# A mixture-of-experts kernel: a quad combined over three rounds of slots, residual through memory, all its normalisations on ScalarE

**Trace summary.** The page is one execution under the profiler, slowest core; times in us unless marked ns, Lnnn a source line. Parts: engine busy times, 40 slices in busy tenths (PEclk is TensorE's granted clock), DMA queues, the critical chain, the costliest instruction groups (busy, mean ns, idle before and its releaser), DMA issues.

```text
span 592.2 us, 13199 instructions
## 1 busy us (share of the span) xinstructions
PE 467.4 (79%) x3793; PEld 447.0 (75%) x3793; DVE 443.2 (75%) x1816; ACT 342.9 (58%) x986; POOL 385.1 (65%) x364
## 2 busy tenths in 40 slices
PE   0487898999999977987949779999998998988000
PEld 0476898989998877977848779999988887878000
DVE  2554796989898989888766665554598988989664
ACT  1122436464554524344435356777899999999643
POOL 1865565555454466677777777777777777377770
PEclk9988999999999989999868699999999999999655
DMA  8597877787868681416935346666666667575321
GB/s 197 180 285 253 302 221 261 242 275 237 281 214 303 213 289 69 154 52 226 304 107 153 110 122 183 185 182 181 186 163 187 180 177 189 139 189 138 102 67 44
DMA packets 124117, 111.66 MB, mean 189 GB/s; under 512 B 8048, under 2 KB 110736, under 8 KB 123920
## 3 DMA queue, kind: packets, MB, share of 16 engines
q1 hardware_dynamic: 114112, 93.34, 50.8%
q0 software_dynamic: 8192, 16.79, 10.3%
q10 hardware_dynamic: 1744, 0.69, 0.8%
HBM read 65.18 MB, written 37.75 MB: 174 GB/s over the span
## 4 chain that ended last, share of the span: by engine, by line
PE 30%; DVE 27%; ACT 17%; issue 12%; POOL 6%; DMA 6%; DVEq 0%; SPq 0%; POOLq 0%; ACTq 0%
PE AG L665 9%; PE AG L504 7%; ACT hid L893 6%; PE AG L682 5%; POOL gath L447 4%; ACT gath L866 4%; DVE vv L1024 4%; DMA adj_st<-in_adj 3%; DVE st L967 3%; DMA xhat<-in_x 2%; PE TR L651 2%; DVE sm L1015 2%; PE GP L682 2%; DVE topi L1083 2%; ACT xn L743 2%
## 5 line engine op out<-in xcount | busy, mean ns | idle before, releaser
L447 POOL DMA_INDIRECT gath<-expert_outputs,pos x128 | 131.2, 1025 | 46.2 <-issue 45.9
L437 POOL DMA_INDIRECT expert_inputs<-xhat,pos x128 | 125.9, 983 | 41.1 <-issue 37.7
L665 PE MATMUL AG<-pack,hid 128*128 x768 | 125.2, 287 | 13.1 <-DVE ysb L1303 6.2
L665 PEld LDWEIGHTS AG<-pack,hid 128*128 128x128 f32 x768 | 104.0, 197 | 21.8 <-issue 21.2
L504 PE MATMUL AG<-zp,mask_even 128*128 128x258 f32 (+1 forms) x512 | 79.7, 300 | 10.4 <-DVE vv L1024 8.9
L504 PE MATMUL AG<-zp,mask_odd 128*128 128x258 f32 (+1 forms) x512 | 79.7, 299 | 8.4 <-DVE vv L1024 5.1
L1303 DVE TENSOR_TENSOR ysb<-AG,pack 128x128 f32<-128x128 f32 x192 | 54.5, 284 | 37.6 <-PE AG L665 37.2
L781 ACT ACTIVATE ee<-vv,neg 128x256 f32<-128x256 f32 x64 | 32.6, 509 | 84.0 <-DVE vv L1024 83.2
L893 ACT ACTIVATE hid<-AG,wc 128x128 f32<-128x128 f32 x216 | 66.3, 370 | 23.2 <-PE AG L682 22.9
L414 POOL TENSOR_SCALAR mask_even<-adj_st 128x1024 fp32r<-128x1024 int32 x16 | 48.1, 3007 | 45.1 <-DMA adj_st<-in_adj 33.5
L504 PEld LDWEIGHTS AG<-zp,mask_even 128*128 128x128 f32 x512 | 67.8, 197 | 12.6 <-issue 11.2
(11 more groups left out here) (145 smaller groups left out, 964.9 us busy)
## 6 DMA issues: line engine op xcount, KB each, us to landing
adj_st<-in_adj SPq DMA_DIRECT2D x32, 1024.0 KB, 6.1
expert_inputs<-zero SPq DMA_DIRECT2D x48, 256.0 KB, 8.0
xs<-expert_inputs SPq DMA_DIRECT2D x48, 256.0 KB
expert_outputs<-ysb SPq DMA_DIRECT2D x48, 256.0 KB
xhat<-in_x SPq DMA_DIRECT2D x8, 512.0 KB, 7.5
xhat<-xn SPq DMA_DIRECT2D x8, 512.0 KB, 3.4
out<-h SPq DMA_DIRECT2D x16, 256.0 KB, 2.3
xb<-xhat SPq DMA_DIRECT2D x7, 512.0 KB, 3.5
```

The lines of the kernel that those rows point to most:

```text
L437: pool.indirect_dma_start(xs_d[g][:, :], bass.IndirectOffsetOnAxis(ap=pos[:, b, k, t:t + 1], axis=0), xhat2[:, b * T + t, :], None).then_i ...
L447: pool.indirect_dma_start(gath[c % 4][:, t * KSEL + k, :], None, y_d[g][:, :], bass.IndirectOffsetOnAxis(ap=pos[:, n // T, k, n % T:n % T ...
L665: m = nc.tensor.matmul(YB[r % 2][:, 0:H], hid[:, r % 4, half, :], pack[:, bass.ds(e, 1), W2C + half * H:W2C + (half + 1) * H] .rearrange(" ...
```

**Starting point.**

| | before |
|---|---|
| device time, median of 3 | 595.16 us |
| profiled execution: its time, its span | 593.95 us, 592.2 us |
| busy in the span: TensorE, VectorE, ScalarE, GpSimd | 79%, 75%, 58%, 65% |
| ScalarE, tenths busy in 40 slices | 1122436464554524344435356777899999999643 |
| GpSimd, tenths busy in 40 slices | 1865565555454466677777777777777777377770 |
| GpSimd gathers, 128: busy, idle before them | 131.2 us, 46.2 us |
| GpSimd mask passes, 16 and 16: idle waiting for an adjacency load | 33.5 us and 24.9 us |
| DMA read and written, rate over the span | 65.18 MB, 37.75 MB, 174 GB/s |

**Task.**

```python
x = x + gnn(layernorm(x), ...)            # x: 8 x 1024 x 128, adj: 8 x 1024 x 1024, float32
x = x + ffn(layernorm(x), ...)
...
gate_logits = x @ gate_w + gate_b         # in ffn, x is the normalised tensor
topk_vals, topk_idx = top_k(gate_logits, 2)       # 16 experts
topk_w = softmax(topk_vals)
h = relu(einsum('bsh,ehf->bsef', x, w1) + b1)
expert_out = einsum('bsef,efh->bseh', h, w2) + b2
moe = sum(topk_w[..., None] * take_along_axis(expert_out, topk_idx))
y = x + moe
return (y - mean(y)) / sqrt(var(y) + EPS) * gamma + beta
```

**Change tried.** The residual is no longer rebuilt: SyncE stores `x1b` of each graph (512 KB) to memory in the first stage and loads 256 KB of it for each quad, and VectorE's upkeep of `mean2` and `std2` goes. ScalarE now normalises all four tiles of a quad. The pieces of a quad are spread: weighing, sums and row statistics in round c, their aggregation, deviation, beta and normalisation in round c + 1, gamma and residual in round c + 2, with two buffers each for the sum and the residual. Expert numbers are read for two rounds at a time by TensorE and VectorE.

```diff
+    x1_d = nc.dram_tensor("residual", (P, NT, H), f32).ap()
...
-        mean2 = sb("mean2", [P, NT])
-        std2 = sb("std2", [P, NT])
...
-        yc = xh1[:, 0:QT, :]
-        uc = xh1[:, QT:2 * QT, :]
+        yc = [xh1[:, 0:QT, :], xT[:, 0:QT * H].rearrange("p (t d) -> p t d", d=H)]
+        uc = [xh1[:, QT:2 * QT, :], xb[:, 0:QT, :]]
...
-        ACT_NORMS = 2
...
+            def keep_x1(b):
+                sp.wait_ge(dve_h, pair_no(1, b + 1, PAIRS - 1) + 1)
+                sp.dma_start(x1_d[:, b * T:(b + 1) * T, :], x1b[:]).then_inc(x1_kept, 16)
+            def x1_load(c):
+                wait(sp, dve_out, c - 1)
+                if c < 2:
+                    sp.wait_ge(x1_kept, 16 * NB)
+                sp.dma_start(uc[c % 2], x1_d[:, c * QT:(c + 1) * QT, :]).then_inc(x1_in[c % 2], 16)
...
                 copy_x(b)
+                if b > 2:
+                    keep_x1(b - 3)
                 for p in range(2):
                     adj_load(b, p)
                 clear(pieces)
...
+            keep_x1(NB - 3)
             keep(NB - 3)
             sp.wait_ge(pe_ag, pair_no(1, NB - 1, PAIRS))
             sp.wait_ge(dve_mask, NB * PAIRS)
             sp.wait_ge(pool_mask, NB * PAIRS)
+            keep_x1(NB - 2)
             sp.dma_start(pack[:, :, 0:F], w1_d.rearrange("e h f -> h e f")).then_inc(pack_in, 16)
...
-                    out_store(o - C0, u)
+                    out_store(o - C0 - 2, u)
+                    x1_load(o - C0)
...
+            keep_x1(NB - 1)
             for g in range(NG):
                 start, end = O0[g], O0[g + 1] - 2
                 for o in range(start, end):
-                    oct_io(o, g, o % 2 if o >= C0 else None)
+                    if o == C0 - 2:
+                        x1_load(0)
+                        x1_load(1)
+                    oct_io(o, g, o % 2 if o >= C0 + 2 else None)
                 if g + 1 < NG:
                     arrived(g + 1)
                 for u in range(2):
-                    oct_io(end + u, g, u if end >= C0 else None, following=(g + u, g + 1))
-            for c in range(CT, CQ):
+                    oct_io(end + u, g, u if end >= C0 + 2 else None, following=(g + u, g + 1))
+            for c in range(CT - 2, CQ):
                 out_store(c, c % 2)
+                if c + 2 < CQ:
+                    x1_load(c + 2)
...
+                n = 2 * OCT if s < O0[NG] * OCT else LAG
                 return nc.values_load_multi_w_load_instructions(
-                    emap[0:1, bass.ds(s, OCT)], engines=(mybir.EngineType.PE,), min_val=0, max_val=E - 1,
+                    emap[0:1, bass.ds(s, n)], engines=(mybir.EngineType.PE,), min_val=0, max_val=E - 1,
...
-            def gated(c, u):
-                act.wait_ge(gathered[c % 4], (c // 4 + 1) * 16 * QT * KSEL)
-                for n in range(QT * KSEL):
-                    t, k = n // KSEL, n % KSEL
-                    gate = gates[:, bass.ds(c * QT + t, 1), k:k + 1].rearrange("p o k -> p (o k)")
-                    m = nc.scalar.activation(gath[c % 4][:, n, :], gath[c % 4][:, n, :], ACT.Copy, scale=gate)
-                m.then_inc(act_gated, 1)
-            def combine(c):
-                wait(act, dve_out, c)
-                for t in range(QT):
-                    nc.scalar.activation(uc[:, t, :], xhat2[:, bass.ds(c * QT + t, 1), :].rearrange("p o d -> p (o d)"),
-                                         ACT.Identity, scale=std2[:, bass.ds(c * QT + t, 1)],
-                                         bias=mean2[:, bass.ds(c * QT + t, 1)]).then_inc(act_x1c, 1)
+            def gated(c, rows):
+                if rows[0] == 0:
+                    act.wait_ge(gathered[c % 4], (c // 4 + 1) * 16 * QT * KSEL)
+                for n in rows:
+                    t, k = c * QT + n // KSEL, n % KSEL
+                    m = nc.scalar.activation(gath[c % 4][:, n, :], gath[c % 4][:, n, :], ACT.Copy,
+                                             scale=gates[:, t, k:k + 1])
+                if n == QT * KSEL - 1:
+                    m.then_inc(act_gated, 1)
+            def combine_rstd(c):
                 rsqrt(mvc[:, :, 1], dve_varc, c + 1, lnc[:], rc0[:], act_lnc, act_rsc)
 
-            def combine_norm(c):
-                act.wait_ge(dve_rstdc, c + 1)
-                for t in range(ACT_NORMS):
-                    m = nc.scalar.activation(yc[:, t, :], yc[:, t, :], ACT.Identity, scale=rc0[:, t:t + 1],
+            def combine_norm(c, tiles):
+                if tiles[0] == 0:
+                    act.wait_ge(dve_rstdc, c + 1)
+                y = yc[c % 2]
+                for t in tiles:
+                    m = nc.scalar.activation(y[:, t, :], y[:, t, :], ACT.Identity, scale=rc0[:, t:t + 1],
                                              bias=nmc[:, t:t + 1])
-                m.then_inc(act_nc, 1)
-            def oct(o, last=False, quad=None, early=False):
+                if t == QT - 1:
+                    m.then_inc(act_nc, 1)
+            GATED = {0: (0,), 1: (1,), 2: (2, 3), 3: (4, 5), 4: (6, 7)}
+            NORMED = {5: (0,), 6: (1,), 7: (2, 3)}
...
-                    if quad is not None and r == 0:
-                        gated(*quad)
-                    if quad is not None and r == 3:
-                        combine(quad[0])
-                    if quad is not None and r == 6:
-                        combine_norm(quad[0])
+                    if o >= C0 and r in GATED:
+                        gated(o - C0, GATED[r])
+                    if o > C0 and r == 1:
+                        combine_rstd(o - C0 - 1)
+                    if o > C0 and r in NORMED:
+                        combine_norm(o - C0 - 1, NORMED[r])
...
-            for c in range(CT, CQ):
-                gated(c, c % 2)
-                combine(c)
-                combine_norm(c)
+                oct(o, last=o == O0[NG] - 1)
+            for c in range(CT - 1, CQ):
+                if c >= CT:
+                    gated(c, range(QT * KSEL))
+                combine_rstd(c)
+                combine_norm(c, range(QT))
...
+                wait(dve, x1_kept, (i - 1) * 16)
...
-            def keep_stats(b):
-                link(V.scalar_tensor_tensor(std2[:, bass.ds(b * T, T)], mv[:, 1, :, 1], EPS, rstd[:, 1],
-                                            ALU.add, ALU.mult))
-                link(V.tensor_copy(mean2[:, bass.ds(b * T, T)], mv[:, 1, :, 0]))
...
+            def add_outputs(c):
+                dve.wait_ge(act_gated, c + 1)
+                y, y2 = yc[c % 2], gath[c % 4].rearrange("p (t k) d -> p t k d", k=KSEL)
+                link(V.tensor_tensor(y, xhat2[:, c * QT:(c + 1) * QT, :], y2[:, :, 0, :], ALU.add))
+                me.wait()
+                V.tensor_tensor(y, y, y2[:, :, 1, :], ALU.add).then_inc(dve_gath, 1)
+            def combine_stats(c):
+                dve.wait_ge(dve_gath, c + 1)
+                dve.sem_inc(passed, 1)
+                for t in range(QT):
+                    link(V.bn_stats(stc[:, t, :], yc[c % 2][:, t, :]))
+            def combine_var(c):
+                settled()
+                for t in range(QT):
+                    m = V.bn_aggr(mvc[:, t, :], stc[:, t, :])
+                    if t < QT - 1:
+                        link(m)
+                m.then_inc(dve_varc, 1)
+            def combine_rstd(c):
+                dve.wait_ge(dve_varc, c + 1)
+                newton(rc0[:], rc1[:], mvc[:, :, 1], act_rsc, c + 1)
+                V.scalar_tensor_tensor(nmc[:], mvc[:, :, 0], -1.0, rc0[:], ALU.mult, ALU.mult)\
+                    .then_inc(dve_rstdc, 1)
+            def add_beta(c):
+                dve.wait_ge(x1_in[c % 2], (c // 2 + 1) * 16)
+                link(V.tensor_tensor(uc[c % 2], uc[c % 2], beta[:].unsqueeze(1).broadcast_to([P, QT, H]), ALU.add))
+            def times_gamma(c):
+                dve.wait_ge(act_nc, c + 1)
+                link(V.tensor_tensor(yc[c % 2], yc[c % 2], gamma[:].unsqueeze(1).broadcast_to([P, QT, H]), ALU.mult))
+            def add_residual(c):
+                me.wait()
+                wait(dve, o_out[c % 2], c // 2 * 16)
+                V.tensor_tensor(oc[:, c % 2, :, :], yc[c % 2], uc[c % 2], ALU.add).then_inc(dve_out, 1)
+            def combine(c, r):
+                if c > 1 and r == 1:
+                    times_gamma(c - 2)
+                if c > 1 and r == 2:
+                    add_residual(c - 2)
+                if c > 0 and r == 0:
+                    combine_var(c - 1)
+                if c > 0 and r == 3:
+                    combine_rstd(c - 1)
+                if c > 0 and r == 4:
+                    add_beta(c - 1)
+                if r == 6:
+                    add_outputs(c)
+                if r == 7:
+                    combine_stats(c)
...
+            combine_var(CT - 1)
+            times_gamma(CT - 2)
+            add_residual(CT - 2)
+            combine_rstd(CT - 1)
+            add_beta(CT - 1)
+            times_gamma(CT - 1)
+            add_residual(CT - 1)
```

(58 more changed lines are left out.)

**Outcome.** The edit saved 0.57% of the run time.

| | before | after |
|---|---|---|
| device time, median | 594.21 us (9 runs) | 590.96 us (9 runs, 586.70 to 592.84) |
| ratio to before, 95% interval | | 0.9943 (0.9916 to 0.9970) |
| profiled execution: its time, its span | 593.95 us, 592.2 us | 586.70 us, 585.0 us |
| busy: TensorE, VectorE, ScalarE, GpSimd | 79%, 75%, 58%, 65% | 79%, 74%, 57%, 65% |
| DMA read and written | 65.18 MB, 37.75 MB | 69.37 MB, 41.94 MB |

The kernel is faster by 0.57%.

A forecast was written before the change was run, and what follows sets the result against it. ScalarE was taken to bound the combining rounds and GpSimd's gathers the end, so only GpSimd's pause could be gained: -7 + 0.9 + 1 = -5.1 us, giving 590.0 us, range 585.5 to 597.0.

The forecast's parts named there:

- three terms: Whole kernel: about 7 us gained from GpSimd's pause, 0.9 us lost behind the last gather, 1 us lost to the new stores.
- Relief of ScalarE: Rounds that also combine, held by ScalarE: four rebuilds removed (1.7 us), two normalisations added (0.9 us), 0.8 us saved a round.
- Rounds 12 to 19 then save 8 x 0.8 = 6.4 us, and round 12 about 1 us more: Combining rounds: lighter ScalarE work, and round 12 no longer normalising, save 7.4 us together.
- The pause gives at most 7.5 us, so I expect about 7 us from it: GpSimd's wait for round 19's stores, 7.54 us ahead of 514.32 us, limits the gain; about 7 us expected.
- GpSimd's own pace: Last 48 gathers: beyond the pause GpSimd is the bound, and whatever the last rounds save further is lost.
- The tail: Last quad: ScalarE normalises four tiles where two engines took 0.88 us for two each, costing 0.9 us.
- The first stage: Graph loading: eight 512 KB stores share the adjacency loads' queue and SyncE waits for VectorE's last residual sum, costing 1 us.
- a risk: First stage: seven graphs each start 2 us later, adding 14 us, 604 us; slower by over 1% was given 0.13.

**Why the prediction was nearly right, and where it wasn't.**

Forecast: 590.0 us, a fall of 5.1 us from 595.16; measured: 590.96 us, a fall of 3.3 us from 594.21 (0.9943, interval 0.9916 to 0.9970), and 4.0 us in a second set (0.9960, 0.9921 to 1.0000). The forecast lies just outside the first interval on the side of more gain. That it came so near is luck in part: of its three terms the gain was put too high by 1.0 to 1.4 us and the cost in the first stage by 1 us, and the two errors cancel.

**Main cause.** The end of the kernel hangs on when the outputs of round 19 have landed in memory: only then does GpSimd begin the last 48 gathers. In all nine profiled executions they begin 3.1 to 4.9 us after the second store of round 19 is issued and take 62.2 to 64.0 us from the first start to the last; outside the kernel with the residual rebuilt on ScalarE the span ends 77.8 to 79.6 us after they begin. Rounds 12 to 19, which combine a quad beside their slots, fell from 81.55 us in the one profile before to 75.92 and 75.52 us in two profiles of the changed kernel, because ScalarE has less work in each and because its pieces are spread between the slots. That is the gain; 0.8 us of it is given back in the tail, the combining of the last quad behind the last gather. In the traces the gathers begin 7.9 us earlier: 5.6 us of it are these rounds, 0.3 us the rounds before them, and 2.0 us an earlier end of the first stage (first store of round 0 at 317.07 and 315.09 us), which differs by more than that between executions of equal code.

**Relief of ScalarE: right in kind and size.** The forecast said that ScalarE holds the rounds that also combine. It took four rebuilds (1.7 us) off a round and put two normalisations (0.9 us) on it, 0.8 us net. The traces give 10.06 us of ScalarE work a round before and 9.30 after (10.07 and 9.17 by the busy shares of 425 to 505 us instead of 460 to 500). With the rebuild put back and everything else kept, the kernel took 605.98 us and rounds 12 to 19 took 85.76 us, +9.8 us: without the residual in memory the rest of the change, which includes two more normalisations on ScalarE, would be a loss of 2%.

**The step that failed: "Rounds 12 to 19 then save 8 x 0.8 = 6.4 us, and round 12 about 1 us more".** They saved 5.6 to 6.0 us, not 7.4 (5.0 to 5.2 us by the second stores of the rounds), and not simply because ScalarE had less to do. With ScalarE's pieces kept in two bursts instead of spread over the slots, its work per round was 9.48 us, 0.6 us below that of before, but rounds 12 to 19 took 80.11 us and the kernel 594.84 us, no less than before (594.01 us in the same set). All the rest of the change, the relief with it, bought 1.4 us of the 5.6 without the spreading; the spreading brought the other 4.2. It is not a gain by itself either: with the pieces spread and the rebuild put back the rounds were 4.2 us longer than before the change. The two work together, and what else changed in these rounds (three rounds for a quad instead of one, second buffers) was not taken apart. The forecast had no term for the spreading; it took ScalarE's busy share for a limit that converts one to one. In the changed kernel that is no longer so at all: with 7 of 8 weighings of these quads left out, ScalarE was busy 32.2 of 40 us and the rounds fell by 1.0 us only. They fell by 4.2 us (and the kernel to 582.67 us) when three quarters of VectorE's second sum, beta and gamma of these quads were left out as well. I read this as rounds held by the hand-over between three engines that are each busy 34.5 us or more of 40 in both profiles; as VectorE was never relieved alone, that it is not VectorE by itself is not shown.

**"The pause gives at most 7.5 us, so I expect about 7 us from it": mixed.** The forecast read GpSimd's one long pause, ahead of the last 48 gathers, as the most that can be gained. The pause shrank from 7.54 to 3.52 us while its end came 7.92 us earlier: a pause is the distance between two chains, and the gathers ahead of it also came earlier, by 3.9 us (the first by 1.9 us, and 80 of them in 103.6 instead of 105.6 us), without the code of that part having changed. So the size of the pause was no bound on the gain. In a second execution of the same kernel it was 1.93 us with the same end (506.58 us). No run used the pause up, so that GpSimd's own pace caps the gain was argued and not shown.

**The tail: +0.9 us forecast, 0.77 measured.** From the last weighing's start to the end of the last sum it was 579.91 to 589.34 us before and 571.90 to 582.10 us after, 9.43 against 10.20 us. The forecast had said that ScalarE alone normalises the last quad more slowly than the two engines together. With two normalisations given back to VectorE the norms took 0.88 us again, the tail 9.79 us, and rounds 12 to 19 0.9 us more; the time, 589.91 us, did not move. So no effect of "all normalisations on ScalarE" on the time is seen.

**The first stage: +1 us forecast, none seen.** The forecast expected the eight stores of 512 KB to slow the adjacency loads, and SyncE to wait for VectorE ahead of the next load; as a risk, 2 us in each of seven graphs, 604 us in all. An adjacency load lands 6.1 us after issue before and 6.9 us after the change, but with the residual rebuilt and no such store it was 7.2 us, so the stores are not shown to be the reason. GpSimd's masks waited 2 us less for the loads, and without the stores the stage took 0.5 us more, not less. Only five of the eight stores are issued ahead of an adjacency load, and each of the five 0.05 us after the instruction before it (the first at 84.30 us), so SyncE did not wait for VectorE there; the other three come after the last adjacency load.

**Not in the forecast: reading the expert numbers of two rounds at once.** Against before, rounds 0 to 3 take 3.0 us less and rounds 4 to 11 2.7 us more, every second one of them 8.6 to 8.9 us instead of 8.0: VectorE's longer stop at its head leaves TensorE idle for 0.38 to 0.60 us. With the reads of each round put back alone both were as before (41.77 and 64.29 us; by the second stores of the rounds the first four differ by 0.25 us only) and the kernel took 587.83 us (0.9892, 0.9851 to 0.9933), with rounds 12 to 19 unchanged at 76.0 us: perhaps 2 or 3 us better than the whole change, which its interval does not prove.

**Open.** The two profiled executions of the changed kernel (586.70 and 586.43 us) lie 4.3 and 3.4 us below their medians, and no profile caught one near the median. The accounting that leaves the first stage out is 5.6 to 6.0 us from the rounds, less 0.8 us of tail, some 5 us, against 3.3 and 4.0 us between medians. The difference is not explained; the times of the rounds come from one profile before and two after the change.

On a quad's pieces the Trainium skill bears ("ScalarE: Activation LUTs", What ACT_TABLE_LOAD costs): activations back to back overlap by about 93 ns. The trace agrees: eight weighings in a row take 2.44 us where the record of each lasts 0.388 us on average, 0.09 to 0.10 us of overlap each. By that sentence, spreading should cost nothing as long as the neighbour is another activation, and the work per round of the burst (9.48 us) and of the spread (9.30 us) does not speak against it.

**What to carry to other kernels.**

Find the transfer or the store that the last long chain waits for, and count only the work ahead of it; here that was round 19, and a tail behind it at its full price. An engine at 98% is not yet a limit that converts one to one: look whether its extra work comes in bursts between the small pieces that feed the others. Here some 0.6 to 0.8 us of 10 less work a round came with 1.4 us in eight rounds as long as the pieces came in bursts, and with 5.6 us once they were spread. When such an engine is relieved, the next bound is close (here within 1 us of eight rounds), so test by leaving work out before building more relief.

**What the runs showed of the hardware that was not expected.**

- Reading expert numbers into registers stops VectorE: 0.97 to 1.31 us at the head of a round for 13 numbers, 1.48 to 1.76 us for 21 (rounds 4 to 11). Beside the shorter stops TensorE ran on; beside the longer ones it stood for 0.38 to 0.60 us. Reading more at a time and half as often left rounds 12 to 19 the same (75.9 against 76.0 us).
- GpSimd's indirect DMAs keep nearly one pace: a record of 0.94 us for most of them (up to 1.70 us) and 0.30 us between two. 48 of them took 62.2 to 64.0 us in all nine traces, with a DMA busy share of 0.46 to 0.59 meanwhile. The record ends before the data is there: the last gather starts at 569.40 us, is over at 570.34, and releases ScalarE at 571.90 us. The Trainium skill says so too ("Perfetto Trace Analysis", DMA Instruction — SWDGE (GPSIMD)): the end in the profile is that of making the descriptors, not of moving the data.
- Seven executions with the same first stage issued the first store of round 0 between 313.83 and 318.91 us, a spread of 5 us that is larger than the 3.3 and 4.0 us between the medians.
